# One product of a constant tile ahead of two of the eight turns of the self attention's probabilities

## The chip, the cores and the metric

The kernel runs on 8 cores of one Trainium2 chip, in two dies of four. A batch element goes to two cores, and every core computes 128 of its 256 rows with no exchange between cores. The time is the device time of the slowest core in microseconds (us), as a median of several executions.

## What is computed

One decoder layer over x (4 x 256 x 128) and a context (4 x 1601 x 128): self attention of 16 heads with a rule that drops keys, cross attention of 16 heads over the context, and a gated mixture of experts.

```python
x = x + attn(layernorm(x))         # per head: softmax(att) @ v, then a projection
x = x + xattn(layernorm(x), ctx)   # softmax(q k^T / sqrt(8)) @ v over 1601 keys
x = x + ffn(layernorm(x))          # 8 experts, best 2 of them, and 2 shared ones
return x
```

Of the self attention the change touches the last step: the probabilities of each head are transposed on TensorE, so that they can be multiplied with the values.

## The kernel before

Each engine has its own instruction list, written out by hand, and semaphores between them. There is no scheduler: what stands in the function of an engine runs in that order.

The self attention runs from about 20 us on. VectorE (DVE) joins raw scores and penalty for one head after another (L1116), ScalarE (ACT) takes the exponential into `sprobs` (L954), TensorE (PE) transposes the result against `ident` into the PSUM tile `p_mx` (L655 the 128 columns of the first key tile, L656 the 64 that are left of the second), and DVE (L1109, pairs 0, 1, 3, 5, 6) or ACT (L945, pairs 2, 4, 7) copies a pair of heads into `sprobsT`. A pair's bank of `p_mx` is free once the pair two before it has been copied (`turned_kept(pair - 2)`). `turn_probs(pair)` is this step on PE; it is called for pairs 0 to 7.

Two pairs make a quad of four heads, which is then multiplied with the values by `self_sums(quad)` (L673, 16 recorded products of 32 columns of the array each). `SUMS_BEHIND = (2, 4, 7, 7)` puts quad 0 behind pair 2, quad 1 behind pair 4, quads 2 and 3 behind pair 7. ACT copies the sums (L950), PE turns them (L680), DVE normalises them, PE turns the row (L700), projects it (L707), adds and turns again (L711), and makes the queries of the cross attention (L714). The cross attention and the experts fill the time from there to the end.

`keep_warm(n, bank)` multiplies the constant bf16 tile `warm` (all minus ones) n times with itself, 128 x 128 against 128 x 512, into a bank whose content nobody reads. Before, it stands eight times ahead of pair 0 (`WARM_SELF`), once ahead of L700, eight times behind L714 (`WARM_QUERIES`), and at the start, around the first maxima of the cross attention and among the experts. All of them are recorded under L545.

SP (SyncE) has by then issued all loads but the output; the stacked keys `Kx`, which the first maxima of the cross attention (L741) wait for, are on their way during the turns.

Of the kernel before, what the change touches and what calls it, by code (L numbers as in the profile page):

```python
# [112 lines left out]
WARM_SELF = 8  # L113
WARM_QUERIES = 8
WARM_HIDDEN = 4
PIECE = -(-S // 4)
PIECE_AT = [round(i * (S - PIECE) / 3) for i in range(4)]
SETS = 4
# [71 lines left out]
def build(nc, x3, ctxT, w_all, cols, row_bias, masks, out):  # L190
    with ExitStack() as ctx:
# [3 lines left out]
        def ps(name, shape):  # L195
            return ctx.enter_context(nc.psum_tensor(name, shape, F32))
# [106 lines left out]
        p_mx = ps("p_mx", [P, 4, BANK])  # L303
# [64 lines left out]
        def turned_kept(pair):  # L368
            by_act = pair in ACT_KEEPS
            return (turned_act if by_act else turned_dve,  # L370
                    sum((q in ACT_KEEPS) == by_act for q in range(pair + 1)))
# [169 lines left out]
        def _(pe):  # L541

            def keep_warm(n, bank=p_mx[:, 3]):
                for _ in range(n):
                    pe.matmul(bank, warm[:, 0:P], warm[:], start=True, stop=True)  # L545
# [98 lines left out]
            def turn_probs(pair):  # L644
                if pair >= 2:
                    pe.wait_ge(*turned_kept(pair - 2))
                else:
                    pe.wait_ge(k_split, len(KHALVES) * 2 + 1)
                if pair == 0:
                    keep_warm(WARM_SELF, p_mx[:, 0])  # L650
                for s in range(2):
                    h = 2 * pair + s
                    pe.wait_ge(sexp_ready, h + 1)
                    o = p_mx[:, pair % 2, s * PT_HEAD:(s + 1) * PT_HEAD]
                    pe.transpose(o[:, 0:OWN], sprobs[:, h, 0:P], ident[:])  # L655
                    mm = pe.transpose(o[:, OWN:PT_HEAD], sprobs[BLOCK:OWN, h, P:T], ident[BLOCK:OWN, BLOCK:OWN])  # L656
                mm.then_inc(turned, 1)
# [25 lines left out]
            for pair in range(NP):  # L683
                turn_probs(pair)
                if pair == 1:
                    raw_scores(1, (0, 1))
                    raw_scores(1, (2, 3))
                for quad in range(QUADS):
                    if SUMS_BEHIND[quad] == pair:
                        self_sums(quad)  # L690
# [38 lines left out]
            def max_set(idx):  # L729
# [9 lines left out]
                for i in range(2):  # L739
                    k0 = PIECE_AT[2 * u + i]  # L740
                    mm = pe.matmul(p_mx[:, 2 * (idx % 2) + i, 0:PIECE], Qx[:, p, s, :], Kx[:, p, k0:k0 + PIECE],  # L741
                                   start=True, stop=True)
# [128 lines left out]
            pe.matmul(p_first[:, E_RT:FIRST], x2cT[:], w[:, W_1S:W_1S + 2 * P], start=True, stop=True).then_inc(shared_made, 1)  # L871
            keep_warm(WARM_HIDDEN, p_s0[:])

# [180 lines left out]
        def _(dve):  # L1054
# [142 lines left out]
            def take_set(idx):  # L1197
# [3 lines left out]
                nc.vector.tensor_reduce(set_max[:, p % 2, n // 2, n % 2:n % 2 + 1],  # L1201
                                        p_mx[:, 2 * (idx % 2):2 * (idx % 2) + 2, 0:PIECE],
                                        AX.XY, ALU.max).then_inc(set_taken, 1)
# [182 lines left out]
```

## Time and profile before

| | us |
|---|---|
| median of 3 executions | 101.91 (101.8 to 102.21) |
| the profiled execution, its own time | 101.06 |
| its span on the slowest core (core 0) | 99.3 |
| spans of the eight cores | 97.3 to 99.3 |

### The profile page before, as it was taken

How to read it: one execution, taken by the hardware profiler on the slowest of the kernel's cores; microseconds unless marked ns; L12 is line 12 of the kernel's file. 1: busy time of each engine (PE TensorE's matmuls, PEld its weight loads, DVE VectorE, ACT ScalarE, POOL GpSimd, SP SyncE). 2: the span in 40 equal slices, each digit the busy share in tenths (PEclk: the TensorE clock that was granted, in tenths of full speed). 3: DMA queues.
4: the chain of work that ended last, by engine and by line, in shares of the span. 5: the costliest groups of instructions: out<-in, count | busy, mean ns of one | idle time of the engine just before them, and what ended most of it. 6: DMA issues, size and time to landing. Idle time of an engine off the chain costs nothing.

```text
span 99.3 us, 2453 instructions; the slowest of 8 cores (97.3 to 99.3 us)
## 1 busy us (share of the span) xinstructions
PE 92.0 (93%) x946; PEld 58.2 (59%) x946; DVE 65.8 (66%) x179; ACT 60.8 (61%) x135; POOL 27.8 (28%) x63
## 2 busy tenths in 40 slices
PE   4989998999999988999999999999999999996980
PEld 1325645636665956444676757666578588773560
DVE  1260399998947266789997998949984910238851
ACT  5015039788791222892765878698789989821760
POOL 2072989994000007781130301010101010003000
PEclk9999999999995559999999999999999999999999
DMA  1979962649999930000000000000000000000000
GB/s 32 220 237 299 386 244 106 218 137 137 144 237 240 204 76 7 0 3 0 0 7 3 0 0 0 7 0 0 7 0 0 7 0 7 0 0 0 7 0 26
DMA packets 2716, 7.44 MB, mean 75 GB/s; under 512 B 400, under 2 KB 912, under 8 KB 2576
## 3 DMA queue, kind: packets, MB, share of 16 engines
q1 hardware_dynamic: 2560, 7.27, 28.4%
q8 instruction: 7, 0.11, 0.5%
q14 instruction: 5, 0.04, 0.2%
q10 hardware_dynamic: 144, 0.01, 0.1%
HBM read 5.99 MB, written 1.30 MB: 73 GB/s over the span
## 4 chain that ended last, share of the span: by engine, by line
PE 71%; DVE 15%; DMA 3%; issue 3%; ACT 2%; POOL 1%; POOLq 0%; DVEq 0%
PE p_y L796 12%; PE p_mx L741 10%; PE p_s L769 8%; DVE set_max L1201 6%; PE p_mx L655 4%; PE p_w L769 4%; PE p_mx L656 3%; DMA xin<-in_x 3%; PE p_mx L545 3%; PE p_mx L673 2%; PE p_s L604 2%; PE p_mx L566 2%; PE p_mx L588 2%; PE p_mx L796 2%; PE p_mx L807 1%
## 5 line engine op out<-in xcount | busy, mean ns | idle before, releaser
L1201 DVE TENSOR_REDUCE set_max<-p_mx 128x1 f32<-128x802 f32 x32 | 30.5, 987 | 4.9 <-PE p_mx L741 4.6
L1015 ACT ACTIVATE probs<-p_s 128x512 f32<-128x512 f32 (+2 forms) x37 | 20.0, 564 | 4.8 <-PE p_s L769 4.5
L741 PE MATMUL p_mx<-Kx,Qx 128*128 128x401 bf16 x64 | 15.8, 336 | 0.6 <-DVE set_max L1201 0.6
L796 PE MATMUL p_y<-probs,Vx 128*32 128x128 f32 (+1 forms) x392 | 14.9, 269 | 0.0
L769 PE MATMUL p_s<-Qx,Kx 128*128 128x256 bf16 (+3 forms) x77 | 12.7, 262 | 0.0
L796 PEld LDWEIGHTS p_y<-probs,Vx 128*32 128x32 f32 (+1 forms) x392 | 10.5, 109 | 3.5 <-ACT probs L1015 1.7
L1015 ACT ACTIVATE probs<-p_w 128x512 f32<-128x512 f32 (+2 forms) x20 | 10.9, 547 | 2.1 <-PE p_w L769 1.4
L526 POOL CAST xmax_cols<-xmax 128x2 bf16<-128x2 f32 (+1 forms) x9 | 1.7, 192 | 30.7 <-DVE xmax L1210 30.7
L769 PEld LDWEIGHTS p_s<-Qx,Kx 128*128 128x128 bf16 (+1 forms) x77 | 6.8, 99 | 3.9 <-issue 0.6
L545 PE MATMUL p_mx<-warm 128*128 128x512 bf16 x23 | 8.0, 501 | 1.2 <-DVE warm L1071 1.2
L924 ACT ACTIVATE k_part<-p_mx,col 128x1024 bf16<-128x1024 f32 (+1 forms) x6 | 5.3, 927 | 4.9 <-PE p_mx L566 4.0
L954 ACT ACTIVATE sprobs<-raw,smin 128x256 f32<-128x256 f32 x16 | 6.9, 498 | 1.3 <-DVE smin L1116 1.3
L741 PEld LDWEIGHTS p_mx<-Kx,Qx 128*128 128x128 bf16 x64 | 5.0, 98 | 4.0 <-issue 1.8
L769 PE MATMUL p_w<-Qx,Kx 128*128 128x256 bf16 (+3 forms) x40 | 7.2, 261 | 0.0
L655 PE MATMUL p_mx<-ident,sprobs 128*128 128x128 f32 x16 | 5.5, 344 | 0.0
L545 PEld LDWEIGHTS p_mx<-warm 128*128 128x128 bf16 x23 | 2.6, 122 | 5.0 <-issue 2.5
L474 POOL MEMSET Kx<- 32x6408 f32 x1 | 5.4, 5432 | 0.1
L484 POOL TENSOR_TENSOR Vx<-vx_raw,rowb 128x256 f32<-128x256 f32 (+2 forms) x6 | 4.5, 774 | 0.5 <-ACT vx_raw L931 0.5
L769 PEld LDWEIGHTS p_w<-Qx,Kx 128*128 128x128 bf16 (+1 forms) x40 | 3.6, 102 | 1.8 <-issue 0.4
L656 PE MATMUL p_mx<-ident,sprobs 64*128 64x64 f32 x16 | 4.6, 286 | 0.0
L505 POOL TENSOR_TENSOR rstd<-var,minus_half 128x1 f32<-128x1 f32 x1 | 0.6, 568 | 14.0 <-DVE var L1171 14.0
L1137 DVE RECIPROCAL xrden<-p_mx 128x14 f32<-128x14 f32 x1 | 0.2, 247 | 6.2 <-PE p_mx L807 6.2
(230 smaller groups left out, 160.0 us busy)
## 6 DMA issues: line engine op xcount, KB each, us to landing
Kx<-scr_k SPq DMA_DIRECT2D x6, 400.2 KB, 9.3
w<-in_w_all SPq DMA_DIRECT2D x1, 1220.0 KB, 12.5
scr_k<-k_part SPq DMA_DIRECT2D x3, 400.2 KB, 5.3
ctx_sb<-in_ctxT SPq DMA_DIRECT2D x1, 800.5 KB, 9.8
mask<-in_masks SPq DMA_DIRECT2D x1, 576.0 KB, 7.1
rowb<-in_row_bias SPq DMA_DIRECT2D x1, 324.0 KB, 10.1
w<-in_w_all SPq DMA_DIRECT2D x1, 320.0 KB, 3.4
xin<-in_x SPq DMA_DIRECT2D x1, 192.0 KB, 3.4
```

Of the source, the lines that this page charges most:

```text
L474: nc.gpsimd.memset(Kx[QK_ROWS:P].bitcast(F32), MINUS_ONES).then_inc(consts_ready, 1)
L484: nc.gpsimd.tensor_tensor(vx[0:rows, c0:c0 + m, :, 0:D], vx_raw[0:rows, c0:c0 + m, :].rearrange("p t (h d) -> p t h d", d=D), rowb[0:rows, ...
L545: pe.matmul(bank, warm[:, 0:P], warm[:], start=True, stop=True)
L655: pe.transpose(o[:, 0:OWN], sprobs[:, h, 0:P], ident[:])
L656: mm = pe.transpose(o[:, OWN:PT_HEAD], sprobs[BLOCK:OWN, h, P:T], ident[BLOCK:OWN, BLOCK:OWN])
L741: mm = pe.matmul(p_mx[:, 2 * (idx % 2) + i, 0:PIECE], Qx[:, p, s, :], Kx[:, p, k0:k0 + PIECE], start=True, stop=True)
L769: mm = pe.matmul(bank_of(scores_turn(n))[0:rows, j * width:(j + 1) * width], Kx[:, p, c * P:c * P + rows], Qx[:, p, heads[0]:heads[-1] + 1 ...
L796: mm = pe.matmul(y_bank[part][tile0:tile0 + VCOLS, y0 + q0:y0 + q0 + width], Vx[0:rows, v0:v0 + VCOLS], probs[0:rows, n % PROBS, col0:col0 ...
L924: nc.scalar.activation(k_part[:, part, k0:k1], p_mx[:].rearrange("p b n -> p (b n)")[:, k0:k1], ACT.Identity, bias=col[:, B_XK:B_XK + 1]). ...
L954: nc.scalar.activation(sprobs[:, h, :], raw[:, h, :], ACT.Exp, bias=smin[:, h:h + 1], scale=-1.0).then_inc(sexp_ready, 1)
L1015: nc.scalar.activation(probs[0:rows, n % PROBS, 0:width], bank_of(scores_turn(n))[0:rows, 0:width], ACT.Exp).then_inc(exp_ready, 1)
L1201: nc.vector.tensor_reduce(set_max[:, p % 2, n // 2, n % 2:n % 2 + 1], p_mx[:, 2 * (idx % 2):2 * (idx % 2) + 2, 0:PIECE], AX.XY, ALU.max).t ...
```

## The change

A tuple names pairs 4 and 6. For these, `turn_probs` multiplies the constant tile once, behind the wait for the bank and ahead of the first transposition, into the half of `p_mx` that the pair's own transpositions then overwrite. Nothing else is altered; no wait is added.

```diff
 WARM_HIDDEN = 4
+WARM_TURNS = (4, 6)
 PIECE = -(-S // 4)
...
                 if pair == 0:
                     keep_warm(WARM_SELF, p_mx[:, 0])
+                elif pair in WARM_TURNS:
+                    keep_warm(1, p_mx[:, pair % 2])
                 for s in range(2):
```

PE's list from the sums of quad 0 to those of quad 1, before (L655 and L656 are the transpositions of a head, L673 the sums with the values; pair 3 is the first two heads here, pair 4 the other two).

```order
L673 MATMUL p_mx<-sprobsT,Vs 32x64 x4
L655 MATMUL p_mx<-ident,sprobs 128x128 [waits sexp_ready,turned_dve]
L656 MATMUL p_mx<-ident,sprobs 128x64
L655 MATMUL p_mx<-ident,sprobs 128x128 [waits sexp_ready]
L656 MATMUL p_mx<-ident,sprobs 128x64
L655 MATMUL p_mx<-ident,sprobs 128x128 [waits sexp_ready,turned_act]
L656 MATMUL p_mx<-ident,sprobs 128x64
L655 MATMUL p_mx<-ident,sprobs 128x128 [waits sexp_ready]
L656 MATMUL p_mx<-ident,sprobs 128x64
L673 MATMUL p_mx<-sprobsT,Vs 32x128 [waits turned_dve,turned_act]
```

The same piece now, where L655, L656, L673 and L545 have become L658, L659, L676 and L546.

```order
L676 MATMUL p_mx<-sprobsT,Vs 32x64 x4
L658 MATMUL p_mx<-ident,sprobs 128x128 [waits sexp_ready,turned_dve]
L659 MATMUL p_mx<-ident,sprobs 128x64
L658 MATMUL p_mx<-ident,sprobs 128x128 [waits sexp_ready]
L659 MATMUL p_mx<-ident,sprobs 128x64
L546 MATMUL p_mx<-warm 128x512 [waits turned_act]
L658 MATMUL p_mx<-ident,sprobs 128x128 [waits sexp_ready]
L659 MATMUL p_mx<-ident,sprobs 128x64
L658 MATMUL p_mx<-ident,sprobs 128x128 [waits sexp_ready]
L659 MATMUL p_mx<-ident,sprobs 128x64
L676 MATMUL p_mx<-sprobsT,Vs 32x128 [waits turned_dve,turned_act]
```

One product of 512 columns stands now between the turns of pairs 3 and 4, and it takes over the wait for ACT's copy of pair 2. Between the sums of quad 1 and those of quad 2, where pairs 5, 6 and 7 are turned, PE's list now reads, from pair 5 to pair 6 (the product is the one row more than before):

```order
L658 MATMUL p_mx<-ident,sprobs 128x128 [waits sexp_ready,turned_dve]
L659 MATMUL p_mx<-ident,sprobs 128x64
L658 MATMUL p_mx<-ident,sprobs 128x128 [waits sexp_ready]
L659 MATMUL p_mx<-ident,sprobs 128x64
L546 MATMUL p_mx<-warm 128x512 [waits turned_act]
L658 MATMUL p_mx<-ident,sprobs 128x128 [waits sexp_ready]
L659 MATMUL p_mx<-ident,sprobs 128x64
```

The lists of the other engines are unchanged.

## Rows read from the trace of the kernel before

**Rows 1.** The page: span, and in 40 slices the tenths of PE's clock and of DMA.

```profile
span 99.3 us, 2453 instructions; the slowest of 8 cores (97.3 to 99.3 us)
...
PEclk9999999999995559999999999999999999999999
DMA  1979962649999930000000000000000000000000
```

**Rows 2.** Spans of the cores and their mean granted clock.

```profile
core 0: 99.3 us, clock 0.966
...
core 2: 98.9 us, clock 0.983
...
core 4: 97.3 us, clock 0.999
core 5: 98.8 us, clock 0.983
core 6: 97.6 us, clock 1.000
```

**Rows 3.** Windows of core 0: stretch, its length, PE busy (instructions), PEclk, DMA, GB/s.

```profile
28.00:30.00 2.00, 2.00 (x24) 1.00 0.96 224
30.00:32.00 2.00, 2.00 (x10) 0.57 0.95 240
32.00:34.00 2.00, 2.00 (x35) 0.50 1.01 208
```

**Rows 4.** The same view of core 1, the first whose clock fell.

```profile
28.00:30.00 2.00, 2.00 (x23) 0.84 0.95 224
```

**Rows 5.** The same view of core 4, whose clock stayed.

```profile
30.00:32.00 2.00, 1.84 (x30) 1.00 0.86 219
```

**Rows 6.** The same view of core 2.

```profile
32.00:34.00 2.00, 1.84 (x33) 0.56 1.04 208
```

**Rows 7.** Timeline of PE on core 0: start, us, line, what, idle before.

```profile
24.82 0.33 PE L655 MATMUL p_mx<-ident,sprobs 128*128 128x128 f32 x1
...
25.74 0.54 PE L673 MATMUL p_mx<-sprobsT,Vs 128*32 128x128 f32 x16
...
28.05 0.54 PE L673 MATMUL p_mx<-sprobsT,Vs 128*32 128x128 f32 x16
...
31.81 1.57 PE L673 MATMUL p_mx<-sprobsT,Vs 128*32 128x128 f32 x32
...
38.25 0.49 PE L714 MATMUL p_s<-w,x1cT 128*128 128x128 f32 x2
```

**Rows 8.** Timeline of PE on core 4.

```profile
24.68 0.33 PE L655 MATMUL p_mx<-ident,sprobs 128*128 128x128 f32 x1
...
36.21 0.49 PE L714 MATMUL p_s<-w,x1cT 128*128 128x128 f32 x2
```

**Rows 9.** Timeline of PE on core 2.

```profile
25.21 0.33 PE L655 MATMUL p_mx<-ident,sprobs 128*128 128x128 f32 x1
...
37.82 0.49 PE L714 MATMUL p_s<-w,x1cT 128*128 128x128 f32 x2
```

**Rows 10.** Timeline of PE on core 5.

```profile
25.41 0.33 PE L655 MATMUL p_mx<-ident,sprobs 128*128 128x128 f32 x1
```

**Rows 11.** Core 0's chain of work that ended last: start, us, what.

```profile
20.27 1.83 PE p_mx L545 x8
...
28.12 0.47 PE p_mx L673 x16
28.59 0.26 PE p_mx L655
28.85 0.20 PE p_mx L656
...
35.28 0.43 PE p_y L545
```

**Rows 12.** Timeline of DVE on core 4, the copy of pair 5.

```profile
29.41 0.56 DVE L1109 COPY sprobsT<-p_mx 128x384 f32<-128x384 f32 x1 [1.34 <-PE p_mx L656]
```

## The prediction

> **What bounds the kernel now.** I read the page first, for the row of TensorE's clock. In slices 13 to 15 of 2.5 us each, about 30 to 37 us, only half the clock is granted [rows 1]. So a stretch of some 7 us runs at 1.2 instead of 2.4 GHz, in a kernel whose chain runs mostly through PE. The second view is the table of the cores. Cores 4 and 6 kept the whole clock and ended at 97.3 and 97.6 us; cores 5, 2 and 0, which lost part of it, ended at 98.8, 98.9 and 99.3 us, and the mean clock goes with it: 0.983, 0.983 and 0.966 [rows 2]; of the other three, one is like core 2 and two are like core 0. The time is that of the slowest core, so what counts is whether the last of the eight keeps its clock.
>
> The windows show where it is lost. On core 0 the clock is whole up to 30 us and 0.57 in the two us behind it, and 0.50 after that [rows 3]; core 1 lost it earlier, before 30 us (0.84 over 28 to 30 us) [rows 4]; core 4, in the same work, had 1.00 over 30 to 32 us [rows 5]; core 2 held it to 32 us and had 0.56 behind that [rows 6]. PE's list is the same on all cores, and what it did before the fall is in the timeline. From 24.82 us core 0 turns pairs of heads, and the only products that are not transpositions are the sums: 16 records at 25.74 us, 16 at 28.05 us, then none until 31.81 us [rows 7]. Between the end of the first and the start of the third lie five pairs of transpositions, some 5.5 us, with one set of sums in their middle. All falls lie in this stretch or just behind it. PE is recorded as busy for 2.00 of 2.00 us there [rows 3], so the fall was not one of an idle engine: the dense products had become rare.
>
> Is the stretch on the path? The chain goes through every transposition, 0.26 us for L655 and 0.20 us for L656 with nothing between them [rows 11], so PE sets the pace here. DVE waits 1.34 us for the turned pair 5 [rows 12]. What comes after is a chain too. From the queries (L714) to the end core 0 took 99.3 - 38.25 = 61.05 us, core 4 took 97.3 - 36.21 = 61.1 us, core 2 took 98.9 - 37.82 = 61.1 us [rows 2, 7 to 9]. A us that is gained before L714 arrives at the end whole. The keys that are loaded meanwhile are in by 37.2 us, where DMA falls to nothing [rows 1], and the products that need them (L741) stand in PE's list well behind L714 at 38.25 us; moved forward by the whole gain they would still come behind the load.
>
> **What the fall costs.** From the first transposition of pair 2 to L714: core 0 took 38.25 - 24.82 = 13.43 us [rows 7], core 2, with half as long a loss, 37.82 - 25.21 = 12.61 us [rows 9], core 4 with none 36.21 - 24.68 = 11.53 us [rows 8]. So a long fall costs 1.90 us, a short one 1.08 us.
>
> **What the change adds.** Two products of 512 columns on PE, where PE is the bound. Nothing hides them. Eight in a row took 1.83 us on the chain, 0.23 us each, at half the clock one took 0.43 us [rows 11]. At 2.4 GHz the two cost 2 x 0.23 = 0.46 us; the lower bound is a little less, should the load of the next weights hide behind them, which the 0.26 us of a transposition may hold; I take 0.44 us. The upper bound is 0.86 us, with both at half clock. Queued behind the products are the turns of pairs 4 to 7, and for these wait the copies of ACT and DVE; DVE's of pair 5 had waited anyhow [rows 12] and comes later by as much. The first product waits for ACT's copy of pair 2 as the transposition did, so there is no new wait. No DMA and no instruction of another queue is moved.
>
> **What it may give.** The product ahead of pair 4 divides the transpositions between the sums of quads 0 and 1, the one ahead of pair 6 those between quads 1 and 2. The longest stretch of transpositions without a dense product is now the 3.2 us from 28.59 us to 31.81 us on core 0, partly at half clock [rows 7, 11]; it becomes about 1.9 us, the turns of pairs 6 and 7 (four heads of 0.46 us). What they are worth to the clock, no row prices: they are few, 0.44 us against some 6 us of turns. The nearest rows are the sums themselves, 0.47 us for a set [rows 11]; core 0 kept its clock past the first set and lost it when the second lay 1.4 us or more back. One product is half a set in time, and denser, as it fills the whole array for each of its 512 columns. The bounds are a gain of nothing and one of the whole 1.90 us.
>
> The Trainium skill, "TensorE: Matmul & The Clock Gate", Part 4, says that a transposition does not count as a busy PE in the way that a product does. The trace agrees: 2.00 of 2.00 us busy with transpositions, and the clock fell [rows 3]. By this rule the two products are the only thing in PE's new list that can count, and the sum would be the forecast below.
>
> **Forecast: all cores keep the clock.** The slowest is then the one that comes to pair 2 last, core 5 at 25.41 us [rows 10]: 25.41 + 11.53 + 0.44 + 61.1 = 98.5 us of span, and with the 1.76 us outside it 100.2 us, 0.8 less than the profiled execution's 101.06 us. The median of the runs is 0.85 us above that execution. A core that starts as late as core 5 and falls as long as core 0 would give 25.41 + 13.43 + 61.1 + 1.76 = 101.7 us, near the median 101.91 us, so I take the median to be of that kind; there the gain is 1.90 - 0.44 = 1.46 us, to 100.45 us. I predict 100.4 us. Chance 0.55.
>
> **Rival 1: some cores still fall, later or for less.** The fall came at different places on different cores, from before 30 us on core 1 to past 32 us on core 2. Two products need not cover all of them, least of all the turn of pair 7 and the sums behind it. A late core with a short fall gives 25.41 + 12.61 + 0.44 + 61.1 + 1.76 = 101.3 us. For it speaks that one of eight is enough; against it, that the late falls are those behind the product ahead of pair 6. Chance 0.15.
>
> **Rival 2: the products do nothing for the clock.** They are a twelfth of PE's time in the stretch, and the engine was recorded full before. If the chip weighs them no more than that, the falls stay as they are and the products cost their own time: 101.91 + 0.44 = 102.35 us, within 0.5%. Chance 0.18.
>
> The Trainium skill, in the table "Why this matters for your kernels" of the same page, bids to leave no idle gaps in PE so as to keep the clock. By that rule alone this stretch has nothing to mend, since the rows show no gap, and the result would be this rival's 102.35 us.
>
> **Rival 3: slower.** Core 1's clock fell before 30 us [rows 4], about where pair 6 is turned (on core 0 from 28.59 + 2 x 0.46 = 29.5 us [rows 11]). If the falls move forward, or come as early on the slowest core, one product or both run at half clock: 0.23 + 0.43 = 0.66 us or 0.86 us, and the median would be 102.57 to 102.8 us. It decides from the point where the fall lies ahead of pair 6's turn on the core that ends last. The same holds should the half clock last one stage longer. Chance 0.12.
>
> **How the numbers follow.** About 0.5% (0.5 us) is what a measurement of this kernel can tell from no change. Faster by more than that, below 101.4 us: the forecast's 0.55 and half or more of rival 1, 0.62 in all. Within it: rival 2 and what is left of rival 1, 0.24. Slower: 0.14, rival 3 and the dearer end of rival 2. The range goes from 100.0 us (the 98.5 + 1.76 = 100.2 us of the profiled execution, less what a cheaper product saves) to 102.4 us, which takes in rivals 1 and 2.
>
> **What would show it.** Right: a mean clock over 0.99 on all cores, no half clock between 28 and 38 us, spans closer together (about 97.7 to 98.5 us), about 12.0 us from the first transposition of pair 2 to the queries (L714, now L717), and 61 us from there to the end. The two products should stand alone in the timeline with some 0.2 us from their start to that of the next transposition. Wrong, by rival 1: one or two cores with a clock of 0.98. By rival 2: five or six cores with 0.97 to 0.98 as before. By rival 3: a fall before the second product, or 0.4 us between the product and the next transposition. The step that I trust least is that two products are enough for the clock, on every core; the costs and the path behind them are read from rows.

## The result and the profile after

The changed kernel took **100.31 us** (median of 6, 99.33 to 104.86) against 101.85 us before (median of 6, 101.01 to 102.21). The ratio of the two is **0.9745, 95% interval [0.9715, 0.9775]**; of the changed kernel it rests on three executions, 99.33, 99.40 and 99.52 us. The ratios count only executions near the fastest of their kernel, and so leave out the other three here, 101.1 and 101.2 us (fallen cores of the kernel's own) and 104.86 us (a whole die at a low clock throughout), while counts over many executions leave out only those of the last kind. By the medians alone the ratio would be 0.985. The same kernel, measured twice more below, gave 0.9884 and 0.9829; over 15 executions its median is 99.60 us, against 101.66 us in 46 executions of the kernel before, which is 2.06 us or 2.0% less.

The forecast was 100.4 us, not below 100.0 us. So the direction was right, and the executions without a fallen core are a whole us faster than forecast. (A "fallen" core is one that ran at half clock for some time, with a mean granted clock of 0.983 or less.)

The table of the cores of the changed kernel, of an execution of 101.20 us:

```profile
core 0: 97.7 us, clock 1.000
...
core 2: 98.1 us, clock 1.000
core 3: 99.5 us, clock 0.983
core 4: 97.1 us, clock 1.000
...
core 7: 97.5 us, clock 0.998
```

Before, clocks of 0.966 and 0.983 were the rule [rows 2]. Now seven of eight cores have the whole clock or less than 0.3% under it, at 97.1 to 98.1 us; core 3 is the exception. On core 0 the windows of PE over the turns (us, PE busy with its number of instructions, granted clock, DMA share, GB/s), which answer to [rows 3], are

```profile
28.00:30.00 2.00, 2.00 (x24) 1.00 1.00 221
30.00:32.00 2.00, 2.00 (x24) 1.00 0.94 242
32.00:34.00 2.00, 1.76 (x29) 1.00 1.02 186
```

The clock is 1.00 where it was 0.57 and 0.50. PE's timeline on the same core (start, us, line, xcount, idle time before and its releaser), beside [rows 7]:

```profile
27.25 0.27 PE L658 MATMUL p_mx<-ident,sprobs 128*128 128x128 f32 x1 [0.16 <-issue]
...
29.04 0.33 PE L658 MATMUL p_mx<-ident,sprobs 128*128 128x128 f32 x1
29.30 0.27 PE L659 MATMUL p_mx<-ident,sprobs 64*128 64x64 f32 x1
29.51 0.39 PE L546 MATMUL p_mx<-warm 128*128 128x512 bf16 x1
29.73 0.27 PE L658 MATMUL p_mx<-ident,sprobs 128*128 128x128 f32 x1
29.94 0.27 PE L659 MATMUL p_mx<-ident,sprobs 64*128 64x64 f32 x1
...
36.59 0.49 PE L717 MATMUL p_s<-w,x1cT 128*128 128x128 f32 x2
```

The product of pair 6 stands at 29.51 us, and the next transposition starts 0.22 us later. But the one behind that follows in 0.21 us (29.73 to 29.94), where a 128-wide transposition is otherwise followed in 0.26 us (29.04 to 29.30). So 0.05 us of the 0.22 come back, and a product costs **0.17 us**. That of pair 4 lacks its record, as some matmuls do; its place is the gap of 0.16 us ahead of 27.25 us.

The two sums of the prediction's path, on every core: from the first transposition of pair 2 to the queries (L717) 11.87 to 11.89 us, against 11.53 before on a core that kept its clock, so the two products cost 11.88 - 11.53 = 0.35 us. From L717 to the end it is 61.1 us as before (core 0: 97.7 - 36.59 = 61.1).

**Core 3** ended last, at 99.5 us, for another reason. Its start in the timeline of PE, and its windows:

```profile
1.25 3.91 PE L546 MATMUL p_mx<-warm 128*128 128x512 bf16 x11 [1.25 <-DVE warm L1074]
7.28 0.64 PE L554 MATMUL p_w<-ident,xn 128*128 128x128 f32 x2 [2.12 <-DVE xn L1071]
...
23.60 0.27 PE L658 MATMUL p_mx<-ident,sprobs 128*128 128x128 f32 x1
```

```profile
4.00:6.00 2.00, 1.16 (x5) 1.00 1.06 250
6.00:8.00 2.00, 0.72 (x4) 0.86 0.88 228
8.00:10.00 2.00, 2.00 (x6) 0.50 0.98 300
10.00:12.00 2.00, 2.00 (x10) 0.78 1.11 188
```

Its first input was late, PE stood idle for 2.12 us, and the clock halved at 7.5 us. Core 3 came to pair 0 at 23.60 us, some 1.9 us behind the others. Part of that is the late input itself: the first transposition stands at 7.28 us, and at 6.10 to 6.57 us on the others; the rest is the stretch at half clock. In the turns core 3 kept its clock and took the same 11.9 us.

### The profile page after: what moved, and what is told of

Its sections match the earlier page's. It is cut to its first block, busy times and chain, and to the rows that moved or that the text cites. A ratio compares the mean times of both kernels' runs of the same rounds, so it can differ in the third digit from the quotient of the medians.

```text
span 99.5 us, 2455 instructions; the slowest of 8 cores (97.1 to 99.5 us)
## 1 busy us (share of the span) xinstructions
PE 90.2 (91%) x948; PEld 56.6 (57%) x948; DVE 65.7 (66%) x179; ACT 60.9 (61%) x135; POOL 27.8 (28%) x63
## 4 chain that ended last, share of the span: by engine, by line
PE 69%; DVE 17%; DMA 4%; issue 3%; ACT 2%; POOL 1%; POOLq 0%; DVEq 0%
PE p_y L799 12%; PE p_mx L744 10%; PE p_s L772 8%; DVE set_max L1204 6%; DMA xin<-in_x 4%; PE p_mx L658 4%; PE p_mx L546 4%; PE p_w L772 4%; PE p_mx L659 3%; PE p_s L605 2%; PE p_mx L676 2%; PE p_mx L589 2%; PE p_mx L567 2%; PE p_mx L799 2%; PE p_mx L810 1%
## 5 line engine op out<-in xcount | busy, mean ns | idle before, releaser
L546 PE MATMUL p_mx<-warm 128*128 128x512 bf16 x25 | 8.0, 456 | 1.2 <-DVE warm L1074 1.2
L546 PEld LDWEIGHTS p_mx<-warm 128*128 128x128 bf16 x25 | 2.6, 115 | 4.8 <-issue 1.9
L658 PE MATMUL p_mx<-ident,sprobs 128*128 128x128 f32 x16 | 5.1, 318 | 0.0
L659 PE MATMUL p_mx<-ident,sprobs 64*128 64x64 f32 x16 | 4.3, 271 | 0.0
L1112 DVE COPY sprobsT<-p_mx 128x384 f32<-128x384 f32 x5 | 2.7, 554 | 2.0 <-PE p_mx L659 2.0
```

## The experiments

All times are medians; each kernel ran on one chip beside the kernel before. How many **cores** fell, over all executions, tells more than the medians, since a median of the slowest of eight cores mixes a fall with a late start.

### One product alone

```diff
-WARM_TURNS = (4, 6)
+WARM_TURNS = (4,)
```

> The product ahead of pair 4 alone. Theory A (a product protects the transpositions around its own place): it lies in front of quad 1's sums, so it covers the falls that came before 31 us (cores 0, 1, 7), but not those behind 31 us, which had quad 1's sums and nothing else ahead of them (cores 2, 3, 5). Two to four cores show a clock of 0.983 at 31 to 33 us, none 0.966; slowest span about 98.7 us, time 100.5 us. Theory B (only the number of products counts, not their place): like the other single product, both halfway between before and the change, 100.6 us. Theory C (the products gain by what they delay, not by the clock): the clock falls as often as before.

Measured: 100.28 us (99.83 to 101.16, n 4), ratio 0.9859 [0.9743, 0.9975]. Cores of the traced execution and windows of core 1:

```profile
core 1: 98.6 us, clock 0.983
...
core 4: 97.2 us, clock 1.000
```

```profile
30.00:32.00 2.00, 1.90 (x23) 0.98 0.93 250
32.00:34.00 2.00, 1.94 (x22) 0.50 1.02 234
34.00:36.00 2.00, 1.59 (x7) 0.67 0.74 152
```

Five of eight cores fell, all between 31.07 and 32.00 us and none before. Over the four executions 18 of 32 cores had 0.983 and none less. The product of pair 4 takes away the early, long falls and leaves late, short ones. It was expected that two to four cores would fall and the kernel take 100.5 us.

```diff
-WARM_TURNS = (4, 6)
+WARM_TURNS = (6,)
```

> The product ahead of pair 6 alone. Theory A: it lies between the sums of quads 1 and 2, where every late fall was, and it is not far enough from the early ones to leave them: no core or one core falls, at or before 30 us; spans 97.3 to 97.6 us, time 99.2 us, some 0.15 us under the change with both. Theory B: the same as pair 4 alone, 100.6 us. Theory C: falls as often as before, over 101.5 us.

Measured: 100.18 us (99.06 to 101.23, n 4), ratio 0.9797 [0.9681, 0.9914]. 29 of 32 cores kept the clock; the other three had 0.983, 0.983 and 0.966, in three different executions. One product costs 0.18 us (11.71 us from pair 2 to the queries, in this kernel and in the last). Pair 6's product does most of the good by itself; pair 4's alone, which costs the same 0.18 us, left 14 of 32 cores with the whole clock. So it matters where the product stands. With both, 114 of 120 cores kept the clock in 15 executions, and the six others had 0.983. The intervals of the three ratios overlap, and the times alone would not rank these kernels. What the product of pair 4 is there for shows once more in the kernel of the third product without it, below.

### What kind of work, and how much

The same places, another operation. One fp32 transposition instead of each product:

```diff
-                    keep_warm(1, p_mx[:, pair % 2])
+                    pe.transpose(p_mx[:, pair % 2, 0:OWN], sprobs[:, 0, 0:P], ident[:])
```

> In place of each of the two products one more fp32 transposition of 128 columns (0.26 us each on the chain), whose result is overwritten. Theory A with transpositions counting little for the clock: five to seven cores fall as before and the kernel is slower than before by 2 x 0.26 = 0.5 us, 102.3 us. Theory C (any work at these places does it, by its time): the clock stays as with the products, 99.5 us.

Measured: 100.31 us (99.52 to 102.61, n 10), ratio 0.9829 [0.9788, 0.987]. I had expected this kernel to behave like the one before, and it didn't: 50 of 80 cores kept the clock, where before 77 of 368 did (below). Nor did it do what the products do: every execution had a fallen core. To the queries it took 11.75 us where the clock stayed, so a transposition costs 0.11 us here and not the 0.26 us expected. Core 4 of the traced one, at 99.4 us with 0.966:

```profile
28.00:30.00 2.00, 2.00 (x16) 0.77 0.97 188
30.00:32.00 2.00, 2.00 (x10) 0.50 1.05 197
```

Two transpositions at each place:

```diff
-                    keep_warm(1, p_mx[:, pair % 2])
+                    for _ in range(2):
+                        pe.transpose(p_mx[:, pair % 2, 0:OWN], sprobs[:, 0, 0:P], ident[:])
```

> Two fp32 transpositions in place of each product, 0.11 us each by the run with one. Theory D (a transposition counts for the clock too, by the time that it streams): two of them do what one product does, no core falls among the turns, 11.53 + 4 x 0.11 = 11.97 us to the queries, time 99.6 us. Theory A (a product counts, a transposition little): as with one transposition or worse, one to five cores of eight with a clock of 0.983 or less in most executions, over 100.3 us.

Measured: 99.75 us (99.16 to 100.21, n 4), ratio 0.9815 [0.9753, 0.9876]; 30 of 32 cores kept the clock, the others had 0.983; 11.98 us from pair 2 to the queries. That is as good as the products, for 0.1 us more.

A product half as long:

```diff
-                    keep_warm(1, p_mx[:, pair % 2])
+                    pe.matmul(p_mx[:, pair % 2, 0:2 * P], warm[:, 0:P], warm[:, 0:2 * P], start=True, stop=True)
```

> Half a product (256 of the 512 columns) at each of the two places. Theory D: it does as much as one transposition did, so about one core in four still loses the clock, time 100.0 to 100.4 us. Theory A: half a product is worth more than a transposition, few or no falls, 99.3 us, some 0.1 us under the change as it costs 0.11 us less each.

Measured: 101.03 us (99.71 to 102.5, n 4), ratio 0.9882 [0.9795, 0.997]; 19 of 32 cores kept the clock, and each execution had fallen ones. Core 3, at 0.966:

```profile
28.00:30.00 2.00, 2.00 (x20) 0.79 0.92 226
30.00:32.00 2.00, 2.00 (x10) 0.50 0.93 259
```

To the queries it took 11.67 us where the clock stayed. Half a product thus does about what one transposition does. Two products at each place:

```diff
-                    keep_warm(1, p_mx[:, pair % 2])
+                    keep_warm(2, p_mx[:, pair % 2])
```

> Two products ahead of pair 4 and two ahead of pair 6. It prices the products: with the clock kept on all cores in both, the way from the first transposition of pair 2 to the queries takes 11.88 us with one each; with two each 11.88 + 2 x 0.21 = 12.3 us, time about 0.4 us over the change (99.8 us). If the first of two still hides something, the second costs the whole 0.21 us and the first less (11.88 - 11.53 = 0.35 us for two).

Measured: 100.03 us (99.89 to 101.03, n 4), ratio 0.9847 [0.9737, 0.9956]. All 32 cores kept the clock, and it took 12.31 us to the queries: each second product costs (12.31 - 11.88) / 2 = 0.215 us. Core 1 in the timeline:

```profile
29.11 0.61 PE L546 MATMUL p_mx<-warm 128*128 128x512 bf16 x2
29.55 0.27 PE L658 MATMUL p_mx<-ident,sprobs 128*128 128x128 f32 x1
```

The pair takes 0.44 us, and 0.05 us come back behind it. So one product is 0.215 us less 0.05 us, 0.17 us, as in the changed kernel.

All variants side by side. The second column is what a core with the whole clock needs more to the queries than the 11.53 us of before:

| in the turns | longer by | cores that kept the clock |
|---|---|---|
| nothing | | 77 of 368 |
| half a product at both places | 0.14 us | 19 of 32 |
| one transposition at both | 0.22 us | 50 of 80 |
| one product at pair 4 alone | 0.18 us | 14 of 32 |
| one product at pair 6 alone | 0.18 us | 29 of 32 |
| one product at both, the change | 0.35 us | 114 of 120 |
| two transpositions at both | 0.45 us | 30 of 32 |
| two products at both | 0.78 us | 32 of 32 |

At both places, what keeps the clock goes with the time that is added more than with the kind of work. Each variant adds work and moves the later turns back by it; none puts a mere wait of 0.17 us there. That the added work does it, and not the delay, is therefore not shown.

### The late start

```diff
-WARM_FIRST = 11
+WARM_FIRST = 13
```

> The change with 13 instead of 11 products at the start. In the trace of the change core 3 lost its clock once more at 7.46 us, since its clock had risen early, the 11 products had ended at 5.16 us and PE then waited 2.12 us for its first input; that core ended at 99.5 us, the others at 97.1 to 98.1. Theory E (the idle time ahead of the first transposition makes this fall): with 13 no core falls before 20 us, all executions 99.3 to 99.6 us. Against it: where the clock rises late the two more products hold up the first transposition by up to 0.4 us, and the fall may need less idle time than the 1.7 us that is left: no gain, 99.5 to 99.8 us with the same rare slower ones.

Measured: 100.2 us (99.57 to 100.67, n 4), ratio 0.9839 [0.9782, 0.9897]. No core lost its clock at the start, but one fell in the turns (0.983), and with the whole clock the slowest core was still at up to 98.6 us. No gain is shown, and since a fall at the start was rare in the changed kernel too, four executions don't tell whether the longer start prevents it.

### The slowest core of before

The gain was larger than the 1.90 us that a long fall costs by the traces, less the products. So I asked for more traces of the kernel before, unchanged.

> The kernel before, traced once more. In most of its executions the slowest core had a mean clock of 0.949, lower than any core of the trace shown (0.966). Theory L (a longer fall): such a core is at half clock for some 10 us in one piece, from about 29 to 39 us, and takes some 14.2 us or more from the first transposition of pair 2 to the queries, as the eight products behind the queries are then slow as well; span 99.8 to 100.8 us. Theory S (late start, the one I predicted by): the slowest core is one with the fall of core 0 (6.8 us) that began its turns late, 13.4 us to the queries, pair 2 at 25.4 us or later.

Measured: 100.99 us, clocks 0.983 on six cores, 1.0 and 0.966. One more, on another chip:

> The kernel before, traced a third time, in search of a core with a mean clock of 0.949. Theory L: such a core is at half clock for some 10 us in one piece from about 29 us on, and its way from the first transposition of pair 2 to the first maxima of the cross attention is 2 us or more longer than with 6.8 us at half clock or less. Theory S: it is a core with a late start and 6.8 us at half clock.

Measured: 100.97 us, no core under 0.966. Neither showed a longer fall, and both were faster than the usual 101.7 us. The third did:

> The kernel before once more, for a trace of a core of 0.949. Theory L: half clock for some 10.2 us in one piece, beginning before 30 us and reaching over the queries into the eight products behind them, 2.8 us lost. Theory S2: two separate falls.

Measured: 101.39 us. Its cores, the windows and the timeline of core 0:

```profile
core 0: 99.6 us, clock 0.949
core 1: 97.2 us, clock 1.000
```

```profile
28.00:30.00 2.00, 2.00 (x18) 1.00 0.97 220
30.00:32.00 2.00, 2.00 (x24) 0.54 0.92 267
...
36.00:38.00 2.00, 1.97 (x8) 0.50 0.04 8
38.00:40.00 2.00, 2.00 (x10) 0.50 0.00 0
40.00:42.00 2.00, 2.00 (x12) 0.90 0.00 0
```

```profile
24.34 0.33 PE L655 MATMUL p_mx<-ident,sprobs 128*128 128x128 f32 x1
...
37.72 0.79 PE L714 MATMUL p_s<-w,x1cT 128*128 128x128 f32 x2
38.31 1.91 PE L615 MATMUL p_mx<-w,ctx_sb 128*128 128x128 f32 x8
40.02 2.08 PE L545 MATMUL p_y<-warm 128*128 128x512 bf16 x8
...
42.76 0.85 PE L741 MATMUL p_mx<-Kx,Qx 128*128 128x401 bf16 x4
```

Half the clock in one piece from 30.16 to 40.40 us, past the queries at 37.72 us and into the eight products at 40.02 us. From pair 2 (24.34 us) to L714 it took 13.38 us, nearly the 13.43 us of core 0 in [rows 7]; but then 42.76 - 37.72 = 5.04 us to L741 against 4.16 us on cores whose clock is back by the queries. So this fall costs 0.8 us **behind** L714 as well, with 99.6 - 37.72 = 61.9 us to the end, not 61.1. With the 13.38 - 11.53 = 1.85 us ahead of it that is 2.65 us.

How often that happens can be read from the mean clocks of all executions of the kernel before (46 beside these experiments, 368 cores):

| mean clock of the core | cores | mean span | above the whole clock |
|---|---|---|---|
| 1.00 | 77 | 97.03 us | |
| 0.983 | 131 | 97.94 us | 0.91 us |
| 0.966 | 93 | 98.94 us | 1.91 us |
| 0.949 | 67 | 99.87 us | **2.84 us** |

One core in 5.5 is of the last kind, and with eight cores 1 - (1 - 67/368)^8 = 0.80 of the executions should have at least one, if the cores fell independently; 39 of 46 had. It was the slowest core in 37 of 46 (0.80), and these have the median 101.71 us; in the other nine a core of 0.966 was the slowest, with 101.01 us, where the profiled execution stood (101.06 us).

The opposite test: a kernel before with one product less, the one that stands between `cross_values(1)` and the projection's turn, behind the sums.

```diff
             cross_values(1)
-            keep_warm(1, p_y[:])
```

> The kernel before without its one product ahead of the turned row of the self attention (L700), where PE has waits after the sums. Theory L (a long fall lasts because PE has too few products and too many waits between the sums and the queries to win the clock back): more cores at 0.949 than in the kernel before (44 of 248), one of them in the trace, at half clock from about 29 to 39 us; time 102 us or more although 0.2 to 0.4 us of work is gone. Theory S2: 101.4 us, classes as before.

Measured: 101.69 us (100.79 to 103.08, n 9), ratio 0.999 [0.994, 1.004]. Cores and windows of the traced execution:

```profile
core 4: 100.5 us, clock 0.932
...
core 7: 100.2 us, clock 0.949
```

```profile
26.00:28.00 2.00, 2.00 (x22) 0.87 0.86 208
28.00:30.00 2.00, 2.00 (x17) 0.50 0.99 231
40.00:42.00 2.00, 2.00 (x11) 0.72 0.00 0
```

Now 27 of 72 cores had 0.949 or 0.932 (67 of 368 before, none of them 0.932), and core 4 was at half clock from 27.48 to 41.1 us. With this product gone the half clock lasts longer on more cores, so this single product, which stands elsewhere on PE's list, matters for the clock too. The traced fall also began earlier, before the place of the product that is missing, which this edit doesn't explain. The expected 102 us or more didn't come. A reason that fits the table, but that was not tested: the slowest core was of the 0.949 kind in most executions anyhow, and a product less saves its own time.

### A third product

The one fall in the turns that was traced with both products in place (core 7 with the longer start, from 32.38 us) came late, so I put one product more into the wait between the sums of quads 2 and 3. First, the change alone once more on that chip:

> The changed kernel itself, to compare the next two with on one chip: 99.4 us in most executions, one in three with one or two cores of 0.983 and 100.2 to 101.2 us.

Measured: 100.36 us (99.59 to 111.82, n 6), ratio 0.9884 [0.9823, 0.9945]. In the trace no core fell, and it took 11.88 us to the queries again; the slowest, core 4 at 98.8 us, came late to pair 0 (22.96 us). What held it up stands in its page (line, names, shapes, busy us and mean ns, idle time before and its releaser):

```profile
L567 PE MATMUL p_mx<-ctx_sb,w 128*128 128x512 f32 (+1 forms) x8 | 3.0, 520 | 1.6 <-DMA ctx_sb<-in_ctxT 1.6
```

PE waited 1.6 us for the load of the context. The traces show eight cores that came to pair 0 later than 22.4 us; seven of them, core 5 of [rows 10] among them, had waited 0.75 to 1.90 us for this load, and the eighth is core 3 above. The change can't touch this wait.

```diff
                 pe.wait_ge(*turned_kept(2 * quad))
+                if quad == 3:
+                    keep_warm(1, p_mx[:, 0])
                 pe.wait_ge(*turned_kept(2 * quad + 1))
```

> The change and one product more in the 0.2 us in which PE waits between the sums of quads 2 and 3. Theory A or D (what matters is how close the products stand): it strengthens the place where the rest of the falls was seen (32.38 us on one core), at no cost since it fills a wait; 11.88 us to the queries as before, falls among the turns gone in all executions, 99.3 us in the mean of them. Against it: the product is longer than the wait (0.21 to 0.23 us) and delays the last sums by 0.05 us; the remaining falls are those of the start, so the time does not move.

Measured: 99.72 us (99.64 to 100.35, n 6), ratio 0.9861 [0.9815, 0.9907]; all 48 cores kept the clock. Timeline of core 1:

```profile
31.31 0.54 PE L678 MATMUL p_mx<-sprobsT,Vs 128*32 128x128 f32 x16
31.78 0.39 PE L546 MATMUL p_mx<-warm 128*128 128x512 bf16 x1
32.10 0.54 PE L678 MATMUL p_mx<-sprobsT,Vs 128*32 128x128 f32 x16
```

The wait hides half of the product and not all of it: 11.99 us to the queries, 0.11 us more. The same without pair 4's:

```diff
-WARM_TURNS = (4, 6)
+WARM_TURNS = (6,)
```

> The same with the product ahead of pair 4 left out: pair 6's and the one in the wait. It saves 0.18 us of 11.88 (11.70 us to the queries). Theory A or D: as without the extra product, a core in some executions falls early (29 to 30 us), since nothing stands ahead of quad 1's sums: best executions 99.1 us, about one in two with a core of 0.983 or 0.966 and 100.2 us or more. If pair 4's product does nothing, all executions lie at 99.1 to 99.3 us.

Measured: 100.93 us (99.25 to 102.65, n 7), ratio 0.9818 [0.974, 0.9897]. Four cores had 0.966 and one 0.949, in three of seven executions: long falls, which none of the 15 executions with both products showed. The ratio leaves these three out, the median doesn't. That is what pair 4's product is for.

The two candidates once more, side by side on another chip:

> The changed kernel again, beside the next: 99.4 to 99.6 us in half of its executions, the others 99.9 to 101.2 us with one or two cores of 0.983.

Measured: 99.56 us (99.29 to 101.01, n 6), ratio 0.9829 [0.9776, 0.9883].

> The change with the third product, in the wait between the sums of quads 2 and 3. If its six executions without one fall were no luck: again no core under 0.99 among the turns, 99.6 to 99.8 us in all, its median 0.2 to 0.6 us under the changed kernel's although it costs 0.1 us more. If they were: one execution in two with a core of 0.983, and 0.1 us over the changed kernel.

Measured: 99.79 us (99.53 to 104.13, n 6), ratio 0.9873 [0.9798, 0.9947]. Over both chips the third product had 11 of 12 executions without a fallen core, the change 10 of 15. But its best execution (99.53 us) is 0.24 us behind the change's best (99.29 us), and its median over both chips, 99.77 us, is 0.17 us above the change's 99.60 us, where 0.2 to 0.6 us less had been hoped for. It may be steadier; nothing shows it to be faster.

## Why the prediction was right and where it failed

- **What bounds the kernel, and the path: right.** PE sets the pace of the turns, and a us gained ahead of the queries arrived whole: 61.1 to 61.2 us behind L717 on all eight cores, as before.
- **What takes the clock: right as far as it was read.** Two products, for 0.35 us, keep it on 114 of 120 cores; 291 of 368 had lost it before. Rival 2 (nothing happens) and rival 3 (slower) didn't come. That dense products alone can do it was **wrong in part**: two transpositions at each place did as much, one did some of it. PE was recorded as 2.00 us busy in 2.00 us in either case. The rule of the Trainium skill that the prediction weighed ("TensorE: Matmul & The Clock Gate", Part 4, a transposition doesn't count as a product does) agrees with the long turns losing the clock, but not with this run, if it is read as "counts for nothing". The measurement decides. Why the added transpositions help is open, as is whether the work or the delay does it.
- **The price of the products: a little too high.** 0.23 us each was that of a row of eight; beside transpositions one costs 0.17 us, as 0.05 us come back behind it. The 0.44 us should have been 0.35.
- **The failed step: the size of the fall on the core that ends last.** The prediction took the median of before, 101.91 us, to be a core that starts as late as core 5 and falls as long as core 0, for 1.90 us, and so subtracted 1.90 - 0.44 = 1.46 us. The slowest core of before really is in four executions of five one with a mean clock of 0.949, a kind of fall that the profiled execution did not contain. It costs 2.84 us by the means of the table and 2.65 us in the one trace of it, 0.8 of it behind L714, where the prediction's sum had 61.1 us for every core. With it: 101.71 - 2.84 + 0.35 = 99.2 us; measured 99.33 to 99.52 us, and 99.60 us as the median of 15. The clue was there: the profiled execution lay 0.85 us under the median. I explained that by a combination of two things that both stood in the trace, a late start and a long fall, instead of allowing for something that it didn't show. The range's low end, the profiled execution's latest starter, went with that and was too high.
- **The slowest core after** was forecast as a late starter at 98.5 us of span. In the ten executions where no core fell, the last core ended at 97.5 to 98.0 us in nine, and 97.7 + 1.76 = 99.4 us. A late starter with the whole clock did occur in the tenth, at 98.8 us, but it isn't the rule. It was a wait for the context's load, which the profiled execution had too, with 1.27 us on core 5. The median of 100.31 us is only the middle between the three executions at 99.33 to 99.52 us and three at 101.1, 101.2 and 104.86 us with fallen cores; that it lies near 100.4 us does not make the step right.
- **Rival 1** (some cores fall later, for less) is what the change leaves: 5 of 15 executions had one or two cores at 0.983. One of these, core 3 above, fell at the start, not in the turns; the others weren't traced.

## What to carry to other kernels

A stretch in which PE is busy throughout can still lose its clock; look at the granted clock, and try a short added product between the transpositions before rewriting them. Where the time is that of the slowest of many cores, a fall that 18% of the cores have sets four times of five: size it from the spans and clocks of many executions, not from one trace, above all when the trace's own time lies under the median. Price an inserted instruction by its neighbours, and count by how much the next step then starts sooner.

## What was unexpected of the hardware

- The half clock came in different lengths on cores that do the same work: from 30.16 to 40.40 us in one trace of before, from 27.48 to 41.1 us with one product less, but from 31.9 to 35.3 us on core 1 of the kernel with pair 4's product alone. What it costs hangs on the stages that it reaches into.
- A product ahead of an fp32 transposition costs 0.17 us when single and 0.39 us when double, so the second is dearer than the first (0.215 us).
- At the start, one core lost half its clock for some 3 us after a late input and 2.12 us without work at PE, though eleven dense products had just run. On another core 1.10 us without work at this place took nothing (core 4 of the kernel before). It is one case, and no run tested it.
- The four traced executions of the kernel before took 100.97 to 101.39 us, all under the 101.66 us that is the median of its others. Whether that is chance or has to do with being traced stays open.
